# Rows of the first input tiles moved apart by a pad in device memory

**Profiler page.** One profiled execution on the slowest core, in us unless ns is written; L12 is line 12 of the kernel. 1 busy time (PEld: TensorE's weight loads), 2 busy tenths in 40 slices (PEclk: granted clock), 3 DMA queues, 4 the chain that ended last, 5 costly groups with the idle time before them and its releaser, 6 DMA issues. The chain is left out here.

```text
span 833.8 us, 14175 instructions; the slowest of 8 cores (827.8 to 833.8 us)
## 1 busy us (share of the span) xinstructions
PE 656.1 (79%) x5440; PEld 546.4 (66%) x5440; DVE 569.9 (68%) x1367; ACT 209.7 (25%) x455; POOL 25.8 (3%) x31
## 2 busy tenths in 40 slices
PE   4997757657679788897978968877887879878896
PEld 3886545545558677776766757765666768657685
DVE  6865548677776768677586676757556577767766
ACT  5682108667530201101020010201101020112222
POOL 0000000000000000000000000000000000200000
PEclk9999998989999999999999999999999999999999
DMA  8999999999999999999999999999999999999993
GB/s 269 338 339 342 329 340 346 340 335 334 341 317 322 336 339 340 338 331 338 338 336 333 327 334 337 332 340 337 332 328 340 333 339 329 339 332 329 342 342 125
DMA packets 38495, 273.86 MB, mean 328 GB/s; under 512 B 4273, under 2 KB 4658, under 8 KB 5554
## 3 DMA queue, kind: packets, MB, share of 16 engines
q1 hardware_dynamic: 38450, 273.30, 97.5%
HBM read 272.76 MB, written 0.52 MB: 328 GB/s over the span
## 5 line engine op out<-in xcount | busy, mean ns | idle before, releaser
L1010 PE MATMUL agg_ps<-h,eq 128*128 128x258 f16 x4032 | 505.0, 280 | 152.8 <-PEq L346 128.9
L1010 PEld LDWEIGHTS agg_ps<-h,eq 128*128 128x128 f16 x4032 | 391.0, 100 | 254.1 <-issue 164.5
L730 DVE TENSOR_SCALAR eq<-adj_in 128x2048 f16<-128x2048 int32 (+1 forms) x259 | 315.0, 1217 | 221.9 <-DMA adj_in<-in_adj 216.6
L1053 PE MATMUL strip_ps<-y,prob 128*128 (+1 forms) x1024 | 127.0, 277 | 4.3 <-issue 2.2
L1053 PEld LDWEIGHTS strip_ps<-y,prob 128*128 128x128 f32 x1024 | 119.4, 192 | 7.8 <-issue 4.5
L468 ACT ACTIVATE agg_raw<-agg_ps 128x258 f32<-128x258 f32 x63 | 23.7, 386 | 366.4 <-PE agg_ps L1010 364.9
L860 DVE SCALAR_TENSOR_TENSOR prob<-r_row,g_col,mask 128x1024 f32<-128x1024 f32 (+3 forms) x67 | 82.7, 1236 | 3.0 <-ACT g_col L539 0.8
L457 ACT ACTIVATE gt<-adj_in,cst 128x2048 uint8<-128x2048 int32 x32 | 63.5, 1998 | 47.8 <-DMA adj_in<-in_adj 47.7
L413 POOL TENSOR_TENSOR head<-head,a_and_b 128x512 f32<-128x512 f32 x16 | 20.2, 1262 | 686.5 <-DVE head L759 627.1
L759 DVE SCALAR_TENSOR_TENSOR head<-agg_raw,scale_deg,head 128x128 f32<-128x128 f32 x126 | 36.8, 347 | 1.5
L486 ACT ACTIVATE log_var<-mean_var,cst 128x4 f32<-128x4 f32 (+2 forms) x21 | 6.2, 297 | 119.4 <-DVE mean_var L768 119.4
(11 more groups left out here) (120 smaller groups left out, 227.4 us busy)
## 6 DMA issues: line engine op xcount, KB each, us to landing
adj_in<-in_adj SPq DMA_DIRECT2D x254, 1024.0 KB, 9.5
head<-in_x SPq DMA_DIRECT2D x3, 1024.0 KB, 17.3
adj_in<-in_adj SPq DMA_DIRECT2D x3, 512.0 KB, 8.9
head<-in_x SPq DMA_DIRECT2D x1, 640.0 KB, 4.9
head<-in_x SPq DMA_DIRECT2D x1, 512.0 KB, 6.8
adj_in<-in_adj SPq DMA_DIRECT2D x2, 256.0 KB, 8.2
out_rows<-adj_in SPq DMA_DIRECT2D x2, 192.0 KB, 2.0
out_rows<-adj_in SPq DMA_DIRECT2D x1, 128.0 KB, 1.8
```

Of the source, the lines that this page charges most:

```text
L730: nc.vector.tensor_scalar(eq[:, g % EQ_RING, part], adj_in[:, g % ADJ_RING, part], 1.0, None, ALU.is_equal).then_inc(eq_made if g < CHUNKS ...
L1010: mm = nc.tensor.matmul(agg_ps[:, bank, 0:HW], rows, h[:, j, 0:HW], start=first, stop=last)
L1053: mm = nc.tensor.matmul(strip_out(i), prob[:, n % PROB_RING, i * P:(i + 1) * P], y[:, rows, :], start=(n == 0 and i % PER_BANK == 0), stop ...
```

**Timings so far.**

| what | value |
|---|---|
| median of 3 runs | 837.44 us (834.84 to 837.64) |
| the profiled execution's own time | 835.57 us |
| its span on the slowest core, core 1 | 833.8 us |
| spans of the eight cores | 827.8 to 833.8 us |
| busy share PE / DVE / ACT / POOL | 79% / 68% / 25% / 3% |
| share of the 16 DMA engines taken by the kernel's queue | 97.5% |
| read from memory in the span | 272.76 MB, 328 GB/s with what is written |

**Task.**

```python
# layer 0: mean of the neighbours' normalised rows
h = jnp.maximum(_layernorm(x), 0.0)
a = (adj == 1).astype(x.dtype)
x = x + (jnp.einsum('ij,jf->if', a, h) / jnp.sum(a, axis=1, keepdims=True)) @ W0.T + b0
# layer 1: masked attention over the neighbours
h = jnp.maximum(_layernorm(x), 0.0)
wh = h @ W1
e = wh @ a1[:128, :] + (wh @ a1[128:, :]).T
e = jnp.where(e > 0, e, 0.2 * e)
e = jnp.where(adj > 0, e, -9e15)
x = x + jax.nn.elu(jax.nn.softmax(e, axis=-1) @ wh)
return x
```

**Patch.** In device memory, each row (what one partition receives) of the five parts of x and of the first eight adjacency tiles is followed by 320 unused words, 1280 bytes. The adjacency input is split in two tensors for it: `in_first_adj` with tiles 0 to 7 and the pad, and `in_adj` with the other 248 as they were. The loads fetch the same bytes in the same order and number, into the same places on the core.

```diff
--- before.py
+++ after.py
@@ -31,6 +31,8 @@
 OWN_FIRST = 2
 X_PARTS = [2, 2, 4, 4, 4]
 X_CUTS = [2, 4, 8, 12]
+PAD = 320
+PADDED = 8
 LEAK = 0.2
 LN_EPS = 1e-5
 LIFT = 36.0
@@ -46,10 +48,10 @@
 I32 = mybir.dt.int32
 
 
-def two_layer_gnn(nc, x, adj, rows, out):
+def two_layer_gnn(nc, x, first_adj, adj, rows, out):
     D = rows.shape[1] // 3
-    TJ = (x.shape[0] // (P * D) - 2) // BLOCKS
-    STEPS = adj.shape[0]
+    TJ = ((x.shape[0] // P - PAD * len(X_PARTS)) // D - 2) // BLOCKS
+    STEPS = PADDED + adj.shape[0]
     TILE = adj.shape[2]
     CUTS = {STEPS - 2: [0, TILE // 2, TILE], STEPS - 1: [0, TILE // 2, TILE // 4 * 3, TILE]}
     LATE_PIECES = [(g, i) for g in CUTS for i in range(1, len(CUTS[g]) - 1)]
@@ -364,8 +366,9 @@
                 n, first = X_PARTS[q] * TJ, 2 + sum(X_PARTS[:q]) * TJ
                 if q == 0:
                     n, first = 2 + n, 0
+                at, row = (first * D + q * PAD) * P, n * D + PAD
                 sp.dma_start(head[:, first:first + n, :].rearrange("p t d -> p (t d)"),
-                             x[first * D * P:(first + n) * D * P].rearrange("(p f) -> p f", p=P)
+                             x[at:at + row * P].rearrange("(p f) -> p f", p=P)[:, 0:n * D]
                              ).then_inc(x_loaded[q], 16)
 
             load_x(0)
@@ -383,7 +386,8 @@
                         sp.wait_ge(gt_made, own_steps_upto(g - ADJ_RING))
                 for i, (lo, hi) in enumerate(zip(cuts_of(g), cuts_of(g)[1:])):
                     loaded = adj_loaded[g % ADJ_RING] if i == 0 else piece_loaded[g, i]
-                    sp.dma_start(adj_in[:, g % ADJ_RING, lo:hi], adj[g][:, lo:hi]).then_inc(loaded, 16)
+                    tile = first_adj[g] if g < PADDED else adj[g - PADDED]
+                    sp.dma_start(adj_in[:, g % ADJ_RING, lo:hi], tile[:, lo:hi]).then_inc(loaded, 16)
             for b in range(STRIP_BANKS):
                 lo, hi = strip_tiles(b)
                 sp.wait_ge(out_made, b + 1)
@@ -1194,11 +1198,13 @@
             ordered[b] = np.concatenate(parts)
         parts = np.split(rows[order].transpose(1, 0, 2, 3), X_CUTS, axis=1)
         parts[0] = np.concatenate([weights, parts[0].reshape(P, -1)], axis=1)
-        in_maps.append({"in_x": np.concatenate([part.reshape(-1) for part in parts]),
-                        "in_adj": ordered.reshape(BLOCKS * BLOCKS, P, tj * blk), **shared})
+        steps = ordered.reshape(BLOCKS * BLOCKS, P, tj * blk)
+        parts = [np.pad(part.reshape(P, -1), ((0, 0), (0, PAD))).reshape(-1) for part in parts]
+        in_maps.append({"in_x": np.concatenate(parts), "in_first_adj": np.pad(steps[:PADDED], ((0, 0), (0, 0), (0, PAD))),
+                        "in_adj": np.ascontiguousarray(steps[PADDED:]), **shared})
 
     nc = bacc.Bacc("TRN2", target_bir_lowering=False, num_devices=1, dynamic_dma_scratch_size=2048)
-    arrays = {k: in_maps[0][k] for k in ("in_x", "in_adj", "in_rows")}
+    arrays = {k: in_maps[0][k] for k in ("in_x", "in_first_adj", "in_adj", "in_rows")}
     args = [nc.dram_tensor(k, v.shape, mybir.dt.from_np(v.dtype), kind="ExternalInput").ap() for k, v in arrays.items()]
     out = nc.dram_tensor("out_rows", (P, own * tj, d), F32, kind="ExternalOutput").ap()
     two_layer_gnn(nc, *args, out)
```

**Outcome.** Change in run time: -0.44%.

The kernel takes 832.57 us (median of 7 runs, 831.88 to 833.74) against 836.12 us for the kernel before (median of 7, 834.84 to 837.64). The ratio is 0.9956, with a 95% interval of 0.9946 to 0.9966: 3.6 us faster.

The account below looks back on a forecast made before the run. The prediction took the loads to bound the kernel, by the rate at which they arrive. It took 0.8 us off for the slow start: 837.4 - 0.8 = 836.6 us, with 8 chances in 10 for 832.5 to 839.5 us.

Parts of the forecast that it names:

- The base itself: Whole kernel: the time of the kernel before, taken as 837.4 us, from which the forecast gain was subtracted.
- That the loads bound the kernel: Whole kernel: the load queue takes 97.5% of DMA engines' time; VectorE's largest group idles 221.9 us, 216.6 for adjacency tiles.
- The step that failed: Padded loads, some 12 MB in about the first 38 us: gain only there, nothing expected from 20 us on.
- The 1.8 us: Windows from 2 to 10 us: at 335 GB/s their bytes take 6.2 us instead of 8, the most the pad wins.
- the low rate of the start: From 2 to 10 us: 230 to 307 GB/s, caused by where rows lie or by the queue's start.
- The term of 0.8 us: Start of the loads: the part of at most 1.8 us expected to reach the end, taken off 837.4 us.
- The strongest way to the other side: Other 248 tiles: moved base slows the middle from 336 to 333 GB/s, 7 us more, or gains as much; slower 0.07.
- the half per cent that it gave 0.79: Whole kernel: a time within 0.5% of the kernel before, chance 0.79; faster by over 0.5% got 0.14.

**Why the prediction was right or wrong.**

**The direction held, the size didn't, and the place was wrong.** The prediction took 0.8 us off 837.4 us and gave 836.6 us; 832.6 us was measured against 836.1 us before, with a ratio of 0.9956 (0.9946 to 0.9966), so the gain is 3.6 us, over four times the forecast. The range of 832.5 to 839.5 us holds the time by its very edge. The base itself was 1.3 us too high, since the median of the kernel before went from 837.4 us over three runs to 836.1 us over seven; the rest of the miss is that the gain was larger.

**That the loads bound the kernel was right.** The DMA share is 1.00 in the middle before and after, and VectorE's waits for adjacency tiles on the slowest core fell from 216.6 to 213.2 us.

**The step that failed is that the change acts where the padded rows are and nowhere else.** The prediction followed the diff: 12 MB of padded rows in the first 38 us (the last of them landed some 40 us after the first packet), at most 1.8 us to win where the rates were below the usual, nothing from 20 us on. The 1.8 us came from core 1 alone; the mean of the eight cores before (rates that add up to 1104 from 2 to 10 us, not 1040) would have given 1.4 us. In the two traces 0.18 us of the 2.63 us that the mean core gained are there when 20 MiB have landed and 2.45 us come after that, where all rows are unpadded; the mean rate from 100 to 800 us went from 336.1 to 337.5 GB/s. The slow first windows stayed slow (the rates of 2 to 10 us add up to 1077 after and 1104 before as a mean of the eight cores, in GB/s). So 1280 bytes between the rows don't cure the low rate of the start; its cause, which the prediction had left open, stays open. The term of 0.8 us for it measured nothing: with the pad between the rows of x alone the ratio was 1.0004 (0.9992 to 1.0017).

**The main cause is the sizes of the input tensors in device memory, not the gaps between rows.** That sizes act through the places at which the tensors lie is the likely reading, but no place was read. With the rows contiguous again and the spare bytes put behind them, so that all tensors keep the sizes of the change, the kernel took 828.89 us, a ratio of 0.9968 (0.9956 to 0.9981); the change itself, measured again on a chip other than that run's, gave 0.9972 (0.9959 to 0.9984). With the adjacency input split in two but without the spare bytes the ratio was 0.9995 (0.9986 to 1.0003). The runs with and without the spare bytes shared a chip, and their intervals don't meet. With gaps in 240 tiles instead of 8 the kernel took 829.89 us, a ratio of 0.9983; had gaps made the padded loads faster by even 1 us per 20 MB, 10 us less than the 830.71 us of the kernel before would have been due.

**What the sizes did shows in the cores' spans.** Where the gain is, two neighbouring cores (0 and 1, 2 and 3, and so on) end 0.5 to 0.9 us apart; in the kernel before, timed beside them, it was 1.9 to 2.0 us. Both parts of the gain can be read off the spans of the second measurement of the change: the mean core went from 829.02 to 827.07 us (1.95 us), and the slowest core's distance to the mean from 2.58 to 1.78 us (0.80 us). About seven tenths are a higher rate for all, and three tenths that the slowest core is nearer to the others.

The reading is that the two cores of a pair disturb each other's reads, and that how much depends on the places of their data. The packets bear out its first half. Two thirds of those of 8192 bytes take about 309 ns, the mean is 388 ns before and 386 ns after, so each stream loses a fifth of its time in a minority of slow packets. At the ends of the eleven profiled executions one core of a pair often finishes its loads ahead of the other. Of the 12,886 packets of 4096 bytes in the last 4.5 us of a core's loads that started while its neighbour was still loading, 9.5% took over 200 ns; of the 615 that started after the neighbour's last load, none did, and all took 159 ns. Times are counted from each core's first instruction here, as the traces don't tie the cores' times together, and other cores finish in these microseconds too, so this is strong evidence and no proof. The Trainium skill, in HBM Reference under Specifications (TRN2), says that two cores share one domain of memory and have about 358 GB/s each; the 335 to 338 GB/s measured here before and after lie below that. By the same page a core that streams alone reaches about 425 GB/s, and 16 x 8192 B / 309 ns is 424 GB/s, but no run here had a core alone. That the tensors' sizes change how much the neighbours disturb each other is argued from the distances within pairs, not shown.

**What stays open is which relation between places counts.** It isn't the total: the same 2,129,920 spare bytes all behind x gave 1.0005, and all behind the small rows tensor 1.0011. It isn't one spare alone: with the split and the spare behind the first eight tiles 1.0003, with the split and the spare behind x 0.9988 (0.9977 to 0.9998), which may be a part of the gain. It isn't just having the split and more bytes in both tensors, as the kernel with gaps in 240 tiles has them too (0.9983). The full gain came only with exactly the sizes of the change. The traces hold no addresses, so the places themselves weren't read.

**The strongest way to the other side named the right lever.** The prediction said that the split moves the base of the other 248 tiles, which could cost 7 us or gain as much, over the whole middle. The tensors' new sizes did act over the whole middle, by half of that size and to the good, though the split alone did nothing. The prediction held this as a side risk, when it was the only effect that was found. That the gain of 0.44% lies within the half per cent that it gave 0.79, and the time within its range, is luck: both were built on the wrong term.

**Gaps have helped rows that lie much farther apart.** The Trainium skill, in DMA: Bandwidth & Descriptors under Latency and other measured facts, reports copies whose rows lie 4 MiB apart, which went from 103 to 214 GB/s with 4 KiB of padding. Here rows lie 4 to 8 KiB apart, and 1280 bytes of padding changed nothing measurable: the ratio was 0.9972 with the gaps and 0.9968 without them.

**What to carry to other kernels.**

When a kernel is bound by loads on all cores at once, a change to an input's layout can also change the tensors' sizes, and here 0.3% came from that alone. Before a gain is put down to a layout, time a kernel whose tensors have the same sizes but the old layout; where the change covers a few per cent of the bytes, ask first whether the gain lies in those bytes. Compare the spans of neighbouring cores as well as the slowest one: here they showed what the medians could barely resolve.

**What the runs showed of the hardware that wasn't expected.**

- Spare bytes that are never read, behind two inputs of an otherwise equal kernel, took the ratio from 0.9995 to 0.9968 and the distance between neighbouring cores from 1.75 to 0.70 us.
- In the kernel before, the two cores of a pair ended 2.0 us apart on average after some 828 us, and either could be ahead: over 78 executions the first of the pair was the later one in 38, 37, 32 and 26, from the first pair to the fourth. With the change the two stayed together. In the profiled executions the lead of one core of a pair over the other, from 20 to 795 us, was 0.62 MiB before and 0.25 MiB after (root of the mean square), while it changed by about as much in both from one 5 us stretch to the next (0.14 and 0.15 MiB). What keeps it small with these sizes isn't known.
- Slow packets were gone once the neighbour had finished its loads: none of 615 packets of 4096 bytes took over 159 ns, where 9.5% of 12,886 took over 200 ns while the neighbour was loading.
- The same kernel before took 836.12, 830.71, 833.38 and 833.37 us in four series of measurements, the last three on chips of their own. The spread is more than the change is worth.
